# Reloading the stacked keys and queries of a decoder in two halves of the heads

**Profiler page.** The page is one execution under the profiler, slowest core; times in us unless marked ns, Lnnn a source line. Parts: engine busy times, 40 slices in busy tenths (PEclk is TensorE's granted clock), DMA queues, the critical chain, the costliest instruction groups (busy, mean ns, idle before and its releaser), DMA issues.

```text
span 909.2 us, 15407 instructions
## 1 busy us (share of the span) xinstructions
PE 726.8 (80%) x4590; PEld 498.7 (55%) x4590; DVE 689.4 (76%) x3925; ACT 470.8 (52%) x922; POOL 313.0 (34%) x302
## 2 busy tenths in 40 slices
PE   3399623578889787998799787998798789799796
PEld 2034312334667366754577365755566466678685
DVE  4477099789977999679976999689967996995200
ACT  3046622338444864468345854477355845655643
POOL 6000224012432336332433345341432344533453
PEclk9569756669989999999989999999899999989999
DMA  5600173400010007100010017000010001000000
GB/s 174 140 2 3 41 301 105 110 2 7 1 36 2 7 25 182 33 4 12 1 35 1 9 47 172 20 14 1 2 35 1 8 1 36 1 7 0 6 1 6
DMA packets 23725, 36.25 MB, mean 40 GB/s; under 512 B 2399, under 2 KB 21779, under 8 KB 22035
## 3 DMA queue, kind: packets, MB, share of 16 engines
q1 hardware_dynamic: 22923, 28.98, 12.5%
q10 hardware_dynamic: 720, 6.30, 1.7%
HBM read 25.45 MB, written 9.62 MB: 39 GB/s over the span
## 4 chain that ended last, share of the span: by engine, by line
DVE 43%; PE 28%; DMA 11%; issue 7%; ACT 5%; POOL 4%; SPq 1%; DVEq 0%; POOLq 0%; ACTq 0%
DVE Sc L1166 18%; PE bank L788 10%; DVE top_next L1171 9%; DMA QS<-parts_q 6%; PE bank L664 4%; PE bank L794 4%; DVE top_first_sb L1151 4%; DVE nmax L1111 3%; PE bank L680 2%; DMA pool_mem<-parts_qc 1%; DMA parts_k<-kq_p 1%; PE bank L694 1%; DVE yT L1082 1%; PE bank L736 1%; DVE Ec L1178 1%
## 5 line engine op out<-in xcount | busy, mean ns | idle before, releaser
L1043 POOL TENSOR_TENSOR hh<-xe_mem 128x512 f32<-128x512 f32 x128 | 164.8, 1288 | 286.1 <-ACT xe_mem L809 263.1
L1111 DVE TENSOR_REDUCE nmax<-bank 128x1 f32<-128x512 f32 x256 | 165.7, 683 | 70.9 <-PE bank L664 69.9
L1166 DVE MATCH_REPLACE8 Sc<-top_next,Sc 128x77 f32<-128x77 f32 x768 | 161.0, 223 | 0.0
L809 ACT ACTIVATE xe_mem<-bank 128x512 f32<-128x512 f32 x128 | 76.3, 596 | 145.2 <-PE bank L788 145.2
L794 PE MATMUL bank<-hh,w_sb 128*128 128x256 f32 x512 | 136.9, 391 | 10.5 <-POOL hh L1043 10.5
L788 PE MATMUL bank<-x2T,w_sb 128*128 128x256 f32 x512 | 139.7, 397 | 1.4 <-ACT xeT L809 1.4
L788 PE MATMUL bank<-xeT,w_sb 128*128 128x256 f32 x512 | 138.7, 395 | 0.0
L664 PE MATMUL bank<-KS,QS 96*128 96x512 bf16 x256 | 104.0, 432 | 34.8 <-DMA QS<-parts_q 24.9
L861 ACT ACTIVATE pool_mem<-bank 128x512 f32<-128x512 f32 x192 | 106.4, 634 | 29.3 <-PE bank L680 28.8
L1171 DVE MAX8 top_next<-Sc 128x8 f32<-128x77 f32 x768 | 116.2, 224 | 0.0
L794 PEld LDWEIGHTS bank<-hh,w_sb 128*128 128x128 f32 x512 | 96.8, 195 | 32.1 <-POOL hh L1043 15.4
(11 more groups left out here) (135 smaller groups left out, 930.5 us busy)
## 6 DMA issues: line engine op xcount, KB each, us to landing
w_sb<-in_w ACTq DMA_DIRECT2D x3, 2048.0 KB, 13.4
parts_k<-kq_p SPq DMA_DIRECT2D x12, 384.0 KB, 2.7
KS<-parts_k SPq DMA_DIRECT2D x12, 384.0 KB
QS<-parts_q SPq DMA_DIRECT2D x12, 384.0 KB
pool_mem<-parts_qc SPq DMA_DIRECT2D x21, 192.0 KB
parts_q<-kq_p SPq DMA_DIRECT2D x12, 128.0 KB, 1.8
parts_qc<-qc_p SPq DMA_DIRECT2D x24, 64.0 KB, 1.5
pool_mem<-in_x SPq DMA_DIRECT2D x4, 256.0 KB, 3.0
```

The lines of the kernel that those rows point to most:

```text
L809: return nc.scalar.activation(out, in_, ACT.Identity, **more)
L1043: tt(hh[:, i % 2, :], sg[:, i % 2, :], h3s[:, i % 2, :], ALU.mult).then_inc(s["hidden_done"], 1)
L1111: v.tensor_reduce(nmax[:, g, j, t:t + 1], ring[place % RING][:, :], AX.X, ALU.max, negate=True).then_inc(s["maxed"], 1)
L1166: v.match_replace(tile, top, tile, TAKEN).then_inc(s["select_step"], 1)
```

**Old kernel.**

| What | Value |
|---|---|
| median of 3 runs (lowest to highest) | 912.53 us (911.18 to 915.34) |
| the profiled execution's own time, and its span | 911.37 us, 909.2 us |
| busy: TensorE, VectorE, ScalarE, GpSimd | 726.8, 689.4, 470.8, 313.0 us |
| share of the DMA of `QS` in the chain that ended last | 6% |
| TensorE idle ahead of `max` matmuls until `QS` had landed | 24.9 us in 4 waits |
| from the last `QS` issue to landing on that chain, for the four sequences | 13.58, 15.15, 14.36, 14.35 us |
| last `qc` issue to landing, where it is on that chain | 4.25 to 5.02 us |

**Computes.**

```python
def layer(x, ctx):
    # self-attention, h = 16 heads of 8
    q, k, v = heads((x + pe) @ wq + bq), heads((x + pe) @ wk + bk), heads((x + pe) @ wv + bv)
    p = softmax(einsum('bhqd,bhkd->bhqk', q, k) / sqrt(8))
    o = merge(einsum('bhqk,bhkd->bhqd', p, v)) @ wo + bo
    x = layernorm(x + layernorm(o + x + pe) * gamma + beta)
    # cross-attention: the 32 highest of 77 scores of each query
    s, where = top_k(einsum('bhsd,bhnd->bhsn', heads(x @ Wq.T + bq), K(ctx)) / sqrt(8), 32)
    x = layernorm(x + merge(softmax(s) @ V(ctx)[where]) @ Wo.T + bo)
    # experts: the 2 most probable of 8, their probabilities rescaled to a sum of 1
    y = sum(comb[:, e:e + 1] * ((silu(x @ w1[e]) * (x @ w3[e])) @ w2[e]) for e in range(8))
    return layernorm(x + y)
```

**Modification.** Both stacks are read back in two halves of the heads. The first six transfers bring heads 0 to 7 of `KS` and `QS` and raise `kq_moved0`, the next six bring heads 8 to 15 and raise `kq_moved1`. TensorE waits for the first semaphore ahead of `max` step 0 and for the second ahead of `max` step 16. In all of these reloads, those of `qc` and of the context's keys too, each row is also given to the transfer in two pieces: 4 KB pieces for the halves of `KS` and `QS` (24 rows of 8 KB), 4 KB for `qc`. The bytes moved are the same.

```diff
@@ -442,7 +442,7 @@
         s = {n: ctx.enter_context(nc.semaphore(n)) for n in """
             const_in w_attn w_ffn ctx_in pe_in xs_in xu_in0 xu_in1 identb_ok ones_ok zeros_ok queries_clear
             ctx_turned ctxT_ok kc_proj kc_full kc_hi kc_rest kc_mid kc_low kc_saved kc_moved vc_proj vc_done
-            xp_done prep_turned xpT_done kq_proj kqv_taken kq_hi kq_rest kq_mid kq_low q_saved k_saved0 k_saved1 k_saved2 kq_moved v_proj
+            xp_done prep_turned xpT_done kq_proj kqv_taken kq_hi kq_rest kq_mid kq_low q_saved k_saved0 k_saved1 k_saved2 kq_moved0 kq_moved1 v_proj
             scores maxed max_split max_turned mrow_done mrow_moved0 mrow_moved1 scoresT exped value_done
             ot_copied tail_flipped on_done tail_backed ont_done tail_projected resid_done
             var1_done rstd1_done norm1_done mid_done var2_done rstd2_done x1_done x1_biased
@@ -502,12 +502,18 @@
 
         @block.sync
         def _(sp):
-            def load_plain(dst, rows, done):
-
-                for other in range(PARTS):
-                    r = other * PARTS * HD
-                    sp.dma_start(dst[r:r + PARTS * HD, :, :].rearrange("p h n -> p (h n)"),
-                                 rows.rearrange("a (d h) n -> (a d) (h n)", h=H)).then_inc(s[done], 16)
+            def halves(rows):
+
+                return rows.rearrange("p (c n) -> p c n", c=2)
+
+            def of_heads(rows, c, many):
+
+                return rows.rearrange("a (d c h) n -> a d c (h n)", c=H // many, h=many)[:, :, c].rearrange("a d x -> (a d) x")
+
+            def load_rows(dst, rows, at_row, done, c=0, many=H):
+
+                sp.dma_start(halves(dst[at_row:at_row + PARTS * HD, c * many:(c + 1) * many, :].rearrange("p h n -> p (h n)")),
+                             halves(of_heads(rows, c, many))).then_inc(s[done], 16)
 
             def save(dst, parts):
 
@@ -516,12 +522,6 @@
             def save_thrice(dst, parts):
 
                 return sp.dma_start(dst.rearrange("a p n -> p a n"), parts.unsqueeze(1).to_broadcast([P, PARTS, parts.shape[-1]]))
-
-            def load_part(dst, part, rows, done):
-
-                r = part * PARTS * HD
-                sp.dma_start(dst[r:r + PARTS * HD, :, :].rearrange("p h n -> p (h n)"),
-                             rows[part].rearrange("a (d h) n -> (a d) (h n)", h=H)).then_inc(s[done], 16)
 
             def number(u):
 
@@ -548,7 +548,8 @@
                         load_batch(n)
                     elif name == "prep_project":
 
-                        ge(sp, "kq_moved", x.batch(NLOAD * 16))
+                        for c in range(2):
+                            ge(sp, f"kq_moved{c}", x.batch(NLOAD * 16))
                         for part, ready in enumerate(("kq_hi", "kq_mid", "kq_low")):
                             sp.wait_ge(s[ready], x.batch(2, 2))
                             save(q_d[part], kq_p[:, 1, part, :]).then_inc(s["q_saved"], 16)
@@ -556,11 +557,15 @@
                         if x.is_unit(0):
                             sp.wait_ge(s["zeros_ok"], 1)
                             sp.wait_ge(s["queries_clear"], 1)
-                        for part in range(PARTS):
-                            sp.wait_ge(s[f"k_saved{part}"], x.batch(16, 16))
-                            load_part(KS, part, k_d, "kq_moved")
-                        sp.wait_ge(s["q_saved"], x.batch(PARTS * 16, PARTS * 16))
-                        load_plain(QS, q_d, "kq_moved")
+                        for c in range(2):
+                            for part in range(PARTS):
+                                if c == 0:
+                                    sp.wait_ge(s[f"k_saved{part}"], x.batch(16, 16))
+                                load_rows(KS, k_d[part], part * PARTS * HD, f"kq_moved{c}", c, H // 2)
+                            if c == 0:
+                                sp.wait_ge(s["q_saved"], x.batch(PARTS * 16, PARTS * 16))
+                            for other in range(PARTS):
+                                load_rows(QS, q_d, other * PARTS * HD, f"kq_moved{c}", c, H // 2)
                         if x.is_unit(0):
 
                             sp.wait_ge(s["zeros_ok"], 2)
@@ -569,7 +574,7 @@
                                 save_thrice(kc_d[part], kc_p[:, part, :]).then_inc(s["kc_saved"], 16)
                             sp.wait_ge(s["kc_saved"], PARTS * 16)
                             for part in range(PARTS):
-                                load_part(KcS, part, kc_d, "kc_moved")
+                                load_rows(KcS, kc_d[part], part * PARTS * HD, "kc_moved")
                     elif name == "turn_max":
                         sp.wait_ge(s["mrow_done"], x.nth(i, 2))
                         q0, h0 = x.par * U, i * H // 2
@@ -585,7 +590,8 @@
                             sp.wait_ge(s[ready], x.nth())
                             save(qc_d[part], qc_p[:, part, :]).then_inc(s["qc_saved"], 16)
                         sp.wait_ge(s["qc_saved"], x.nth(PARTS - 1, PARTS, 16))
-                        load_plain(query_memory(x)[0], qc_d, "qc_moved")
+                        for other in range(PARTS):
+                            load_rows(query_memory(x)[0], qc_d, other * PARTS * HD, "qc_moved")
                     elif name == "ffn_norm":
                         n = number(x.unit())
                         sp.wait_ge(s["out_done"], x.nth())
@@ -658,8 +664,8 @@
                             misc_last = "context"
                     elif name == "max":
                         g, j, t = i // 8, i % 8 // 2, i % 2
-                        if i == 0:
-                            te.wait_ge(s["kq_moved"], x.batch(NLOAD * 16, NLOAD * 16))
+                        if i % HT == 0:
+                            te.wait_ge(s[f"kq_moved{i // HT}"], x.batch(NLOAD * 16, NLOAD * 16))
                         q0 = x.par * U + t * P
                         mm(bank_in_turn(place, name, x, i)[:, :], QS[0:KR, head(g, j), q0:q0 + P], KS[0:KR, head(g, j), :],
                            start=True, stop=True).then_inc(s["scores"], 1)
```

**Predicted.** The prediction took TensorE's wait for all six stack transfers, once per sequence, as the limit. Gains of 7.5 + 4.5 + 1.5 + 2.5 = 16 us gave 897 us, range 889 to 905, chance of faster 0.89.

**Outcome.** The kernel now needs 1.1% less time.

The changed kernel takes 903.12 us (median; 900.14 to 906.84) against 912.7 us (911.18 to 915.34) in the same comparison. The ratio is 0.9894, 95% interval 0.9844 to 0.9944: 9.6 us shorter. Against 21 executions of the kernel before, timed with the experiments (median 911.4 us, 904.73 to 915.0), it is 8.3 us. The profiled execution took 905.36 us with a span of 903.2 us, so it is one of the longer ones of the changed kernel.

The account below looks back on a forecast made before the run.

Parts of the forecast that it names:

- 7 us for a half landing: In the stack reloads, the first half lands about 7 us after the last issue, against some 14 us for everything.
- 7.5 us for this sequence: First sequence: TensorE waits 16.4 us, VectorE 14.7 us for one landing; nearly the whole 7 to 8 us comes off.
- the second half would end no wait of the score matmuls: Second half is due some 16 maxima, 11 us, later, so its wait should not end last.
- pieces of rows would halve the rate of the queue: Reloads: smaller pieces make them take twice as long, time about 925 us; chance of slower 0.03.
- the second sequence, counted as 4 to 5 us: Second reload: TensorE waits 6.57 us, VectorE is idle for 4 in the ten microseconds behind; gain 4 to 5 us.
- 2.5 us for the pieces: Rows in 48 even pieces: cross-attention query reload, 4.25 to 5.02 us, one microsecond less; two or three in all.
- The last two sequences, 1.5 us: Third and fourth reloads: only 1.9 of 24.9 us of waiting left, experts fill TensorE; 1 to 2 us together.

**Why the prediction was right, and where it was wrong.**

**The main cause: the first sequence.** Ahead of the first unit nothing else is ready, and TensorE and VectorE both stand idle until the stacks have landed. With half the bytes to wait for, the last transfer lands 6.39 us after its issue instead of 13.58, TensorE's wait falls from 16.4 to 9.0 us, and the first row of maxima is 7.05 us earlier. With the halves used in the first sequence alone the kernel takes 900.43 us, ratio 0.9904 to the kernel before; the whole change has 0.9894. With the halves used only in the other three sequences the ratio is 0.9993, interval 0.9967 to 1.0019. The prediction's 7 us for a half landing and 7.5 us for this sequence were right, and so was its claim that the second half would end no wait of the score matmuls: TensorE waits for a landing of `QS` from the reload only once in the whole changed kernel. What the prediction feared, that pieces of rows would halve the rate of the queue, did not happen: the first half landed in half the time with pieces.

**The changed kernel's lead at the first save of cross-attention queries, 9.1 us, is more than that.** The 2 us beyond 7.05 go with the clock. The first unit's score matmuls run mostly at a granted clock of 0.50, the 1.2 GHz level, after TensorE has stood idle for the landing, and the clock is at 1.00 (2.4 GHz) from 63 us in the kernel before and from 52 us in the changed one. That varies between executions: a kernel that does the same as the one before up to this place (only the selection behind it is cut) reached the query save at 99.57 us instead of 101.75. The Trainium skill, page "TensorE: Matmul & The Clock Gate", Part 1, says that the number of slow matmuls differs between runs of one kernel; these two traces agree, with 2.18 us between them. One pair of traces so can't say how much of the 2 us the change brings: three kernels without an early first landing reached the save at 99.57, 99.86 and 101.75 us, four with it at 91.25 to 92.66 us, and the means lie 8.6 us apart.

**Wrong: the second sequence, counted as 4 to 5 us.** The step that failed was to take VectorE's 4 us of idle time in the stretch behind the landing as time that an earlier landing would fill. That idle time lay behind the selection, and belonged to other waits, 1.27 and 0.85 us of it for later score matmuls. VectorE's selection comes ahead of the first row maximum in the fixed order, and TensorE's second step is to turn what the selection leaves, the masked weights `Ec`. In the changed kernel the first two score matmuls run at once, and TensorE then waits 4.77 us for the selection. Only the 1.65 us that VectorE had waited were to be had. They were lost again before the row of maxima of the third unit, in steps that ran at a granted clock of 0.50 where they had run at 1.00, as these rows show. The kernel before:

```profile
177.02:181.02 4.00, 3.03 (x42) 2.16 (x42) 3.29 (x7) 1.88 (x6) 0.00 (x0) 1.00 0.00 0
181.02:185.02 4.00, 2.05 (x15) 1.05 (x11) 2.41 (x9) 1.15 (x4) 0.70 (x1) 1.00 0.00 0
```

and the changed kernel, the same steps:

```profile
167.89:171.89 4.00, 3.85 (x38) 3.21 (x38) 2.21 (x4) 2.53 (x8) 0.00 (x0) 0.50 0.00 0
171.89:175.89 4.00, 3.10 (x11) 1.27 (x9) 2.40 (x9) 0.52 (x2) 0.70 (x1) 0.50 0.00 0
```

From the first transfer of the keys to that row it took 38.96 us before and 38.96 after. What the clock cost can be read from the start of the turning of `Ec` to the start of five score matmuls behind it. The kernel before:

```profile
172.62 1.91 PE L744 MATMUL bank<-ident,Ec 128*77 128x128 f32 x8
181.49 1.24 PE L664 MATMUL bank<-KS,QS 96*128 96x512 bf16 x5
```

and the changed kernel:

```profile
161.72 1.99 PE L750 MATMUL bank<-ident,Ec 128*77 128x128 f32 x8 [4.77 <-DVE Ec L1184]
172.33 2.34 PE L670 MATMUL bank<-KS,QS 96*128 96x512 bf16 x5
```

That is 8.87 us before at a mean clock of 0.81, and 10.61 after at 0.50: 1.74 us more. That is what the earlier landing had brought: the turning starts 17.83 us after the first transfer of the keys instead of 19.60. The two other kernels that use the halves here with the whole selection have the same 0.50 and the same 10.61 us. The kernel that uses them in the first sequence alone took 8.84 us for this stretch at a clock of 0.82. From the first transfer of the keys to the row of maxima it took 37.63 us, 1.33 less than the kernel before, and 1.28 of that is an earlier landing of its whole stacks: TensorE's first score matmul starts 17.49 us after that transfer instead of 18.77. Why the clock did not rise with the halves was not tried. It can't be the halves alone: with the selection cut short and no halves it stayed at 0.50 as well. My own explanation, that the selection alone was in the way, fell too: with the selection of the first unit cut to 8 of 77 scores the change brought 6.1 us in all, and in this stage 2.9. There the next wait was the round trip of the cross-attention queries, whose save took 5.22 us instead of 1.5 while the second half of the stacks was being read. So one wait lay behind another, at nearly the same time.

**Wrong: 2.5 us for the pieces.** I read the falling DMA share within a reload, 0.90 to 0.58, as rows spread unevenly over the engines, which pieces would mend. With the halves kept and whole rows put back, the number of packets was the same (24,589), the first half landed after 6.14 us (6.39 with pieces), and the kernel took 904.69 us, within the scatter of the changed kernel's 900.14 to 906.84. A kernel with the twelve transfers and the pieces, but without the early start in the first sequence, took 910.75 us against 911.4. The small packets, 12 to a transfer, suggest that each transfer ran on 12 of the 16 engines, two rows on each, with pieces or without. The packet records of the traces bear it out: in each of the four reloads, in the kernel before, in the changed one and in the one with whole rows, exactly 12 packets of the stacks were under way at once for most of the time (11.3 to 13.1 us). The Trainium skill, page "DMA: Bandwidth & Descriptors", section "Why a DMA increments its semaphore by 16 and not by 1", says that a transfer is spread over the largest number of engines up to 16 that divides the slowest dimension of both its sides; by that rule, an estimate, 24 rows would go to 12 engines, and pieces within a row change nothing. The packet counts agree, 12 small ones per transfer. The fall in the DMA share was misread: in the reload of the third sequence before, the stacks' packets took 0.75 of the 16 engines' time from 350 to 358 us and 0.74 from 358 to 361. The 0.90 counts 44 packets of about 1.25 us whole in the 4 us in which they start, and another load with them; the 0.58 takes in the end of the reload, at 364.36 us.

**The last two sequences, 1.5 us,** were not there either as far as can be measured: with the halves used in the other three sequences alone the ratio is 0.9993. In the profiled execution the lead grows from 9.09 us at the start of the third sequence's reload to 9.84 at the start of the fourth's. But from one of these starts to the other the traces took 199.85 to 202.18 us without the halves in this place (201.46 in the kernel before) and 200.26 to 201.61 with them, so the 0.75 us are not shown to be theirs. Of the 16 us predicted, the first sequence's 7.5 were there and the other 8.5 were not; the time, 6 us above the 897 predicted, came out inside the range because its upper edge, 905, allowed for a gain of the first sequence alone.

**The end.** In the profiled execution 3.8 us of the lead were given back after the query save of the seventh unit, in stretches whose clock was 0.70 where it had been 1.00 and 0.71 where it had been 0.97. Runs of the same changed kernel lie 6.7 us apart, and the kernel with the halves in the first sequence alone, traced at a span of 897.9 us, did not show the loss at the row of maxima of the last unit: 22.43 us from the query save to it (651.36 to 673.79), as in the kernel before (22.30) and not as in the changed one (23.86). Whether the clock falls there by chance or by how the later steps lie wasn't settled.

**What to carry to other kernels.**

Splitting a transfer pays where every engine behind it is idle; that was one of the four reloads here, and the wait of one engine in the others said little. Before a wait is counted as a gain, read the next step in the order of both engines: in the second reload TensorE's 6.57 us hid 4.77 us of waiting for VectorE, and with VectorE's work cut, the round trip of a small save. A shorter wait is also no gain for sure where the engine's clock then stays low: the steps behind it took 10.61 us at 0.50 where they had taken 8.87.

**What the runs showed of the hardware that was not expected.**

- Rows of 8 KB given in two pieces of 4 KB made the same 24,589 packets as whole rows, and moved at about the same rate (the first half landed after 6.39 and 6.14 us).
- Transfers of 24 rows had 12 packets under way at once for most of a reload, 0.75 of the 16 DMA engines.
- A small save (three transfers of 64 KB) took 5.22 us from its last issue to landing while the stacks were being read on the same queue, and 1.5 us alone.
- Identical instructions up to the first query save ended at 99.57 us in one execution and at 101.75 in another, by where TensorE's granted clock rose from 0.50 to 1.00.
